# Another order of matmuls in a six-layer transformer block on eight cores, with fixed PSUM banks

### What does this kernel compute?

```python
def _favor_phi(x, omega):
    x = x * D_HEAD ** (-0.25)
    u = jnp.einsum('bhsd,dm->bhsm', x, omega)
    nrm = 0.5 * jnp.sum(x * x, axis=-1, keepdims=True)
    phi = jnp.concatenate([jnp.exp(u - nrm), jnp.exp(-u - nrm)], axis=-1)
    return phi * M_FEAT ** (-0.5)
# causal attention of a layer, in chunks; the states of all chunks before are carried along the 1,024 tokens
num = jnp.einsum('bhcij,bhcjd->bhcid', scores, Vc) + jnp.einsum('bhcim,bhcmd->bhcid', Qc, kv_pre)
den = scores.sum(-1) + jnp.einsum('bhcim,bhcm->bhci', Qc, ks_pre)
out = num / (den[..., None] + ATT_EPS)
# a layer
a = jnp.einsum('bsd,de->bse', a, Wo[l]) + bo[l]
h1 = _layer_norm(out + a, g1[l], be1[l])
y = jax.nn.relu(jnp.einsum('bsd,df->bsf', h1, W1[l]) + bf1[l])
y = jnp.einsum('bsf,fd->bsd', y, W2[l]) + bf2[l]
out = _layer_norm(h1 + y, g2[l], be2[l])
# beside the layers
out_q = int8 product of the row-wise quantised layer norm of x with weight_q, rescaled, + bias
result = x + out + out_q
```

### Which lines change?

TensorE's order in a step becomes: keys and values, both score groups, the value projection, the transpose of the first norm, the head projection, all of feed-up, the quantised product, states, attention, logits, the transpose of the second norm, the output projection, the transposes of the keys, all of feed-down. Feed-down is now that of the unit whose feed-up ran in the same step. Feed-up does its eight matmuls on the high part of its input for all four blocks first and then the four on the low part. The ring of banks is replaced by fixed banks with waits of their own: feed-up block 0 shares X0 with scores and key transposes, block 1 X1 with scores, block 2 G1 with logits, block 3 G2 with feed-down, and the head projection shares G0 with the other logits. ScalarE takes its four relus in one run ahead of the features and the plain query features last. VectorE stores the keys after the statistics of the first norm, and masks the scores directly after the states; its quantising work moves behind the division. GpSimd's calls are reordered likewise, and the last step has an order of its own. Copying the late biases moves from VectorE to ScalarE. The one filler matmul near the end stays in step 24.

```diff
+        bank_of = {"kt": X[:, 0, :], "h0": X[:, 0, :], "h1": X[:, 1, :],
+                   "x0": X[:, 2, :], "z1": X[:, 2, :], "z2": X[:, 2, :], "eT": X[:, 2, :], "e": X[:, 2, :],
+                   "qk": G[0], "l0": G[0], "l1": G[1], "h2": G[1], "h3": G[2], "ff": G[2], "wo": G[3], "v": G[3],
+                   "qk1": G[2], "bias_rest": G[2], "warm": G[0], "ff_last": G[0]}
...
-                to = bank("qk", f)
+                if f > 1:
+                    logits_read(f - 1, 0)
...
+                    ck.wait("relu_ready", f - 2, 4, 3)
                     ck.wait("squares_ready", f, 1, 1)
...
-                to = score_bank("kt", f, f - 1)
+                ck.wait("pw_ready", f - 1, 2, 2)
+                ck.wait("relu_ready", f - 2, 4, 1)
+                to = bank_of["kt"]
                 for g in range(NG):
...
+            def hidden(b, ks):
+
+                ck.wait("h1_dim_ready", b, 2, 1)
+                if b % NB == 0:
+                    pe.wait_ge(s["up_lo_ready"], b // NB + 1)
+                hi, lo = up_hi[:, b // NB % 2, :], up_lo[:, b // NB % 2, :]
+                for k in ks:
+                    if k == 0:
+                        ck.wait("pw_ready", min(b + 1, U - 1), 2, 2)
+                    if k == 2:
+                        logits_read(min(b + 1, U - 1), 1)
+                    if k == 3:
+                        ck.wait("t2_ready", b - 1, 1, 1)
+                        if b == 0:
+                            pe.wait_ge(s["e_bias_ready"], 2)
+                            pe.wait_ge(s["e_masked_ready"], 8)
+                    to, cols = bank_of[f"h{k}"][:, 0:T], slice(k * P, (k + 1) * P)
+                    mm(to, hi[:, cols], h1_hi[:, :], start=True, stop=False)
+                    mm(to, lo[:, cols], h1_hi[:, :], start=False, stop=False)
+                ck.wait("h1_lo_ready", b, 1, 1)
+                for k in ks:
+                    mm(bank_of[f"h{k}"][:, 0:T], hi[:, k * P:(k + 1) * P], h1_lo[:, :], start=False, stop=True)\
+                        .then_inc(s["hidden_ready"], 1)
+
+            def feed_down(b):
+
+                to = bank_of["ff" if b < U - 1 else "ff_last"]
+                if b < U - 1:
+                    ck.wait("relu_ready", b, 4, 4)
+                for k in range(FB):
+                    if b == U - 1:
+                        ck.wait("relu_ready", b, 4, k + 1)
                     for n in range(CH):
-                        last = mm(to[:, n * P:(n + 1) * P], relu[:, k, n * P:(n + 1) * P], weights(c, W_2 + k * P),
+                        last = mm(to[:, n * P:(n + 1) * P], relu[:, k, n * P:(n + 1) * P], weights(b, W_2 + k * P),
                                   start=(k == 0 and n == 0), stop=(k == FB - 1), skip_group_check=True)
-                if half == 1:
-                    last.then_inc(s["ff_down"], 1)
+                last.then_inc(s["ff_down"], 1)
...
             for g in steps:
                 if g.a is not None:
                     keys_values(g.a)
                     scores(g.a, 0)
-                if g.c is not None:
-                    feed_down(g.c, 0)
                 if g.a is not None and g.i > 0:
                     scores(g.a, 1)
-                if g.c is not None and g.c < U - 1:
-                    hidden(g.c, 3)
+                if g.closing:
+                    transpose_z("z1", g.b, z1, "z1_ready", "z1_transposed")
+                    attend_states(g.a)
+                    attend(g.a)
                 if g.f is not None:
                     values_in(g.f)
-                keep_warm("warm_ff", g.i, WARM_FILL.get(g.i, (0, 0))[0])
-                if g.closing:
-                    attend_states(g.a)
-                if g.b is not None:
+                if g.b == U - 1:
+                    logits_read(U - 1, 0)
+                    keep_warm(WARM_LAST)
+                if g.b is not None and not g.closing:
                     transpose_z("z1", g.b, z1, "z1_ready", "z1_transposed")
                 if g.f is not None:
                     project(g.f)
                 if g.i == 0:
                     scores(g.a, 1)
-                if g.c is not None:
-                    feed_down(g.c, 1)
-                if g.closing:
+                if g.b is not None:
+                    hidden(g.b, range(FB))
+                if g.quant(Q_TURN) is not None:
+                    transpose_quantised(g.quant(Q_TURN))
+                if g.quant(Q_PRODUCT) is not None:
+                    multiply_quantised(g.quant(Q_PRODUCT))
+                if g.a is not None and g.i > 0 and not g.closing:
+                    attend_states(g.a)
                     attend(g.a)
-                if g.a is not None and not g.closing:
-                    attend_states(g.a)
-                if g.b is not None:
-                    hidden(g.b, 0)
-                if g.quant(2) is not None:
-                    transpose_quantised(g.quant(2))
-                if g.quant(3) is not None:
-                    multiply_quantised(g.quant(3))
                 if g.f is not None:
                     if g.f == 0:
                         exp_biases(range(0, 1), B, "bias_summed")
                     logits(g.f, 1)
                     logits(g.f, 0)
-                if g.closing:
-                    project_out(g.a)
-                if g.a is not None and not g.closing:
+                if g.i == 0:
+                    attend_states(g.a)
                     attend(g.a)
                 if g.more:
                     transpose_z("z2", g.c, z2, "z2_ready", "z2_transposed")
                 if g.pre is not None:
                     transpose_z("x0", g.pre, z0[:, g.pre, :], "z0_ready", "z0_transposed")
                     if g.pre == 0:
-                        keep_warm("warm_x0", g.i, 1)
-                if g.f is not None:
+                        keep_warm(1)
+                if g.i == 0:
+                    transpose_keys(g.f)
+                if g.a is not None:
+                    project_out(g.a)
+                if g.f is not None and g.i != 0:
                     transpose_keys(g.f)
                 if g.b is not None:
-                    hidden(g.b, 1)
-                    hidden(g.b, 2)
-                if g.a is not None and not g.closing:
-                    project_out(g.a)
-                if g.b == U - 1:
-                    hidden(g.b, 3)
+                    feed_down(g.b)
                 if g.i == 0:
-                    exp_biases(range(1, L), X[:, 2, :], "bias_rest_summed")
-                keep_warm("warm_hidden", g.i, WARM_FILL.get(g.i, (0, 0))[1])
+                    exp_biases(range(1, L), bank_of["bias_rest"], "bias_rest_summed")
...
                     ck.wait("ff_down", g.b - 1, 1, 1)
-                    hide(g.b, 0)
+                    for k in range(FB):
+                        hide(g.b, k)
...
                 if g.f is not None:
                     key_features(g.f, 0)
                     key_features(g.f, 1)
                     masked_features(g.f, 0)
-                if g.b is not None:
-                    hide(g.b, 1)
                 if g.i < 0 and g.pre is not None:
                     copy_input(g.pre)
-                if g.f is not None:
-                    query_features(g.f, 0)
-                    query_features(g.f, 1)
                 if g.f is not None:
                     masked_features(g.f, 1)
                 if g.more:
...
                     add_rest(g.b)
                     ck.wait("t1_ready", g.b, 1, 1)
                     norm_stats(t1, 1, lambda: ck.wait("stats1", g.b, CH, CH), "stats1", "mv1")
-                if g.a is not None:
+                if g.i == 1:
+                    input_stats(g.pre)
+                if g.a is not None and g.a > 1:
+                    store_keys(g.a)
+                if g.b == U - 1:
+                    finish(g.c - 1)
+                if g.closing:
                     add_states(g.a)
-                if g.closing:
                     mask_scores(g.a)
-                if g.i == 1:
-                    exp_biases(range(1, L), X[:, 2, :], "bias_rest_summed")
                 if g.f == 0:
                     store_values(g.f)
-                    exp_biases(range(0, 1), B, "bias_summed")
+                    first_biases()
                 if g.pre is not None and g.pre > 0 and g.a is None:
                     normalise_input(g.pre)
                 if g.b is not None:
@@ -1004,33 +1002,28 @@
                     ck.wait("z1_transposed", g.b - 1, 1, 1)
                     ck.wait("h1_scaled", g.b - 1, 1, 1)
                     normalise(z1, t1, 1, "z1_ready")
+                if g.a is not None and not g.closing:
+                    add_states(g.a)
+                    mask_scores(g.a)
                 if g.pre is not None and g.i > 0:
                     normalise_input(g.pre)
-                if g.quant(0) == 0:
-                    dve.wait_ge(s["quant_loaded"], 64)
```

(138 more changed lines are left out.)

135 lines of the change are left out of this document (43 added, 92 removed).

### What does the profiler show before the change?

The page is one execution under the profiler, slowest core; times in us unless marked ns, Lnnn a source line. Parts: engine busy times, 40 slices in busy tenths (PEclk is TensorE's granted clock), DMA queues, the critical chain, the costliest instruction groups (busy, mean ns, idle before and its releaser), DMA issues.

```text
span 317.5 us, 16734 instructions; the slowest of 8 cores (316.6 to 317.5 us)
## 1 busy us (share of the span) xinstructions
PE 296.5 (93%) x7004; PEld 249.2 (78%) x7004; DVE 240.6 (76%) x755; ACT 223.9 (71%) x546; POOL 223.6 (70%) x383
## 2 busy tenths in 40 slices
PE   6687899999999999999999999999999999999863
PEld 4566688888888888887888887888888888888753
DVE  3679687769888669889669889768678777776785
ACT  3565748788778687687697696687787787786431
POOL 6674558768778768787687696687697587777442
PEclk9999999999999999999999999999999999999998
DMA  5512011011111011021000120110111100000001
GB/s 118 189 32 44 20 33 39 12 30 31 29 37 35 19 28 26 24 47 28 26 27 19 33 48 17 35 27 20 31 36 30 35 4 4 4 2 4 21 1 50
DMA packets 11898, 10.25 MB, mean 32 GB/s; under 512 B 1328, under 2 KB 11568, under 8 KB 11824
## 3 DMA queue, kind: packets, MB, share of 16 engines
q1 hardware_dynamic: 11824, 9.19, 11.4%
HBM read 8.66 MB, written 0.52 MB: 29 GB/s over the span
## 4 chain that ended last, share of the span: by engine, by line
PE 69%; DVE 14%; POOL 8%; issue 5%; ACT 2%; DMA 1%; DVEq 0%; POOLq 0%; ACTq 0%
PE G L561 12%; PE X L469 6%; PE G L423 6%; PE G L390 6%; PE G L426 5%; PE G L521 4%; PE B L497 4%; PE B L485 4%; PE X L541 4%; PE B L509 4%; PE G L394 4%; DVE z L790 4%; PE G L391 3%; PE X L451 3%; PE G L441 3%
## 5 line engine op out<-in xcount | busy, mean ns | idle before, releaser
L705 ACT ACTIVATE qm<-G,e_masked 128x256 f32<-128x256 f32 x192 | 76.6, 515 | 0.0
L711 ACT ACTIVATE relu<-G,vec 128x256 f32<-128x256 f32 x72 | 36.3, 505 | 31.0 <-PE G L394 31.0
L1067 POOL TENSOR_TENSOR vep<-mv,powers 128x2 f32<-128x2 f32 x52 | 10.1, 195 | 63.0 <-DVE mv L785 62.5
L561 PE MATMUL G<-w,relu 128*128 128x128 f32 x384 | 52.7, 281 | 0.0
L561 PEld LDWEIGHTS G<-w,relu 128*128 128x128 f32 x384 | 46.7, 191 | 4.4 <-issue 4.4
L693 ACT ACTIVATE feat<-G,e_bias 128x256 f32<-128x256 f32 x48 | 20.1, 471 | 36.4 <-PE G L426 36.4
L1106 POOL COPY vbd<-vtok 32x256 f32<-32x256 f32 x96 | 40.4, 421 | 6.5 <-DVE vtok L864 2.1
L790 DVE TENSOR_SCALAR z<-t,mv,rstd 128x128 f32<-128x128 f32 x88 | 36.3, 454 | 4.8 <-POOL rstd L1069 3.0
L1069 POOL TENSOR_TENSOR rstd<-vep,powers 128x2 f32<-128x2 f32 x52 | 36.4, 699 | 4.1
L423 PE MATMUL G<-lin,coef 64*128 64x256 f32 x192 | 31.3, 402 | 1.6 <-ACT lin L668 1.4
L469 PE MATMUL X<-qm,feat 64*32 64x128 f32 x1536 | 32.0, 275 | 0.2 <-ACT qm L705 0.2
(11 more groups left out here) (118 smaller groups left out, 783.0 us busy)
## 6 DMA issues: line engine op xcount, KB each, us to landing
r<-in_rows SPq DMA_DIRECT2D x20, 112.0 KB, 2.9
w<-in_weights SPq DMA_DIRECT2D x15, 115.0 KB, 2.1
w<-in_weights SPq DMA_DIRECT2D x10, 115.5 KB, 2.4
w<-in_weights SPq DMA_DIRECT2D x10, 96.0 KB, 2.0
w<-in_weights SPq DMA_DIRECT2D x1, 576.0 KB, 8.8
xin<-in_x SPq DMA_DIRECT2D x4, 128.0 KB, 6.3
result<-x_tok SPq DMA_DIRECT2D x4, 128.0 KB, 1.9
r<-in_rows SPq DMA_DIRECT2D x1, 384.0 KB, 7.8
```

The source lines that it names most:

```text
L561: last = mm(to[:, n * P:(n + 1) * P], relu[:, k, n * P:(n + 1) * P], weights(c, W_2 + k * P), start=(k == 0 and n == 0), stop=(k == FB - 1 ...
L705: act.activation(qm[:, g, e, :], bank_of[("l0", "l1")[g], f][:, 0:T], ACT.Exp, bias=e_masked[:, e, f // NB, g:g + 1]).then_inc(s["q_masked ...
L711: act.activation(relu[:, k, :], bank_of[("h0", "h1", "h2", "h3")[k], b][:, 0:T], ACT.Relu, bias=vec[:, b // NB, V_BF1 + k:V_BF1 + k + 1]). ...
```

### How fast was the old version?

| | |
|---|---|
| measured time, median of 3 | 320.75 us (319.25 to 353.48) |
| span of the profiled execution, slowest core | 317.5 us (the cores: 316.6 to 317.5) |
| PE busy | 296.5 us, 93% |
| weight loads (PEld) busy | 249.2 us, 78% |
| DVE busy | 240.6 us, 76% |
| ACT busy | 223.9 us, 71% |
| POOL busy | 223.6 us, 70% |
| granted TensorE clock | 9 tenths or more in all slices but the last (8) |
| chain that ended last | PE 69%, DVE 14%, POOL 8%, issue 5% |

### What was expected?

TensorE was taken to bound the kernel's middle (busy 79.76 of 80 us), with other loops binding after the change. A gain of 8 us over 20 full steps and about 1 at the end took 320.75 to about 312 us, range 303 to 320.

### Faster or slower?

Run time went up by 3.0%.

The new kernel takes 329.86 us (median of 4, 328.14 to 331.23) beside 320.48 us before: a ratio of 1.0305 with a 95% interval of 1.0259 to 1.0352. It is slower by 3%. The profiled execution has a span of 327.2 us on its slowest core, 9.7 us more than before.

The account below looks back on a forecast made before the run.

Parts of the forecast that it names:

- A gain of 0.2 to 0.6 us a step, 0.4 in the mean, over 20 full steps, 8 us in all: Full steps: the net gain kept after other loops begin to bind, out of a step of 12.2 us.
- about 0.1 us for each of eight fewer changes of matmul kind, 0.8 to 1.1 us a step: TensorE's queue: about 13 changes of matmul kind a step become about 5, each costing about 0.1 us.
- VectorE's loop takes 11.2 us round: VectorE: 8.8 us busy a step, plus waits for two inverse deviations and the output projection, about 11.2 us round.
- the chain of mask, feed-up, attention and logits 11.3 to 11.7: New loop: feed-up waits for VectorE's mask of the scores, with states, attention, logits and projection behind; 11.3 to 11.7 us.
- Some tenths more in the first sixteen steps, for VectorE's work on the quantised product: First sixteen steps: VectorE's work for the quantised product adds some tenths of a us.
- About 1 us gained at the end: End of the kernel: attention no longer waits behind feed-down, which gains about 1 us.
- The way to be slower that was named, one chain 12.6 us round, gave 329 us: Mask, feed-up, attention, logits, projection chained with VectorE's normalisation: 12.6 us instead of 11.5, about 329 us; slower by over 2%: 0.13.

### Why was the prediction wrong?

**The main cause of the slowdown was not in the sum at all: TensorE ran out of instructions.** The prediction put the supply of instructions at nothing. The new order puts the 64 matmuls of the states and the 64 of attention side by side; with their weight loads that is 256 instructions in 1.42 us. In up to every third step TensorE stood still inside attention, for up to 2.3 us, with no engine to wait for. On the slowest core of the new kernel attention and logits took 10.7 us longer than in clean steps, against 1.1 us before: 9.6 us, as much as the whole 9.7 us by which the span grew. Five measurements show the cause:

- All 49 pauses without a releaser and of over 0.15 us, on eight cores, stand at the same place of TensorE's instruction count: the matmul behind them is number 187 or 188 of a block of 256.
- With 172 instructions added at the start, where they do nothing, the pauses moved from steps 2, 5, 8, ... to steps 3, 6, 9, ... and stand at the same place of the count, so the count places them and not the work.
- With the states moved beside attention in the kernel before, pauses of 0.2 to 0.9 us appeared there too; in the kernel before itself 95 blocks end inside attention without one.
- With the key logits put between states and attention the pauses became shorter, 0.8 us at most, though that kernel as a whole took 335.09 us for its new waits between engines.
- With half of attention's matmuls left out, which shortens the run to 192 instructions, the new kernel fell from 329.86 to 315.14 us, 14.7 us for some 8 us of work, and what attention and logits took beyond clean steps fell from 8.1 to some 1.5 us a core; the old order with the same left out took 319.45 us.

**A part of those 9.6 us is the clock behind a pause.** In the worst step of the slowest core TensorE was busy for 0.64 us of a 2 us window and then had a granted clock of 0.50, the lower of its levels of 1.2 and 2.4 GHz; the logits took 3.61 us instead of 1.93. Such falls came on some cores and not on others, so the cores differ (321.8 to 327.2 us), and the slowest one counts.

**A gain of 0.2 to 0.6 us a step, 0.4 in the mean, over 20 full steps, 8 us in all: this term was far too large.** Beside the pauses, the 23 steps of the slowest core became 1.6 us shorter together. Steps 9 to 12, in which three cores have no pause, took 48.3 us on them against 48.7 to 48.8 before: 0.1 us a step. So without any pause the full steps would have given some 2 us (an estimate: 22 steps at 0.1 us) and not 8. Of the 18.7 us between the forecast gain of 9 and the 9.7 lost, 9.6 are the pauses, 6.4 this term, 1.1 a later start and 1.6 the end.

**Behind it stood about 0.1 us for each of eight fewer changes of matmul kind, 0.8 to 1.1 us a step: mis-sized.** The shortest comparable steps fell by 0.33 us, from 11.95 to 11.62, most by less. Joining did pay where it was expected: scores 1.20 to 1.09 us, feed-down 2.07 to 1.88, feed-up 1.97 to 1.53 at best, 0.74 together; in most steps feed-up took 1.55 to 1.9. Half of the 0.74 went back at the new neighbours: the head projection, up to the point where feed-up can begin, 0.80 to 0.95 us, the output projection 0.64 to 0.73, key transposes 0.41 to 0.49, the value projection 0.50 to 0.55. No run tells whether these are short waits or the changes of kind that are left.

**That VectorE's loop takes 11.2 us round, and the chain of mask, feed-up, attention and logits 11.3 to 11.7: not tested.** Most steps without a pause took 11.6 to 12.0 us, at or above the upper end, but TensorE itself was busy for 11.50 of the 11.62 us of one of them, and no wait for the mask shows among the large ones. So these loops didn't set the steps, and the steps say only that they took no more.

**Some tenths more in the first sixteen steps, for VectorE's work on the quantised product: right in size, wrong in cause.** Every fourth step took 12.6 us, because ScalarE copies the next layer's feed-up weights ahead of the first norm's output, and feed-up takes 2.2 us instead of 1.6 or so. With the copy moved back behind the squares feed-up fell to 1.5 us, but GpSimd's subtraction came late, and the step stayed at 12.7 us.

**About 1 us gained at the end: missed, and again with a pause.** The part behind the last keys-and-values matmul took 24.3 us instead of 23.7 on the slowest core. In it TensorE stands still for 0.76 us at feed-up, without a releaser, and runs at a granted clock of 0.50 for 6.8 us around that. With the 172 instructions added no pause stands there, and the same part took 21.5 to 22.9 us, less than before on every core. The part ahead of the first keys-and-values matmul took 15.8 us instead of 14.7; why was not pursued.

**The way to be slower that was named, one chain 12.6 us round, gave 329 us, and the time came to 330, but by another mechanism: that it fits is luck.** Of the steps without a pause only the first and every fourth took 12.6 us or more; the loss came in single pauses.

### What carries over to other kernels?

Count the instructions, not only their time: a stretch of very short matmuls uses instructions at 180 a microsecond, and two such stretches that are harmless apart can starve the engine when they are joined. Grouping like matmuls paid little here: 0.74 us a step at the joints, half of which went back elsewhere, and 0.1 us in whole steps. A pause marked "issue" that comes back in every n-th step, and on other cores in the same steps, is a sign of it. Two checks tell whether the count places it: number the engine's instructions in the trace and see whether the pauses share a place modulo 256, or add some matmuls far ahead and see whether the pauses move.

### What did the runs show of the hardware?

TensorE's instructions come by a DMA queue of their own: 56 packets of 16 KB, 0.92 MB in all, about 2.3 a step. Around the pause of 1.48 us the record of that queue has one packet, which started at 160.8 us and took 0.9 us, while the pause ran from 161.75 to 163.23: the matmuls went on some 1.5 us after the packet's own end. In all 49 pauses TensorE went on 2.2 to 3.4 us after a packet had started, 2.5 in the mean. The Trainium skill, in "Runtime: NRT & Kernel Launch", section "Instruction fetch mechanics", says that an engine's instruction memory is refilled in blocks of 16 KiB, 256 instructions each; the trace's packets and the place of the pauses in the count agree with that. The same section calls the cost of passing a block's end "mostly hidden"; here no block's end of the kernel before shows a pause of over 0.15 us, and those of the new one show up to 2.3 us, and the measurement decides.

A pause goes with a packet that starts late. Ahead of the 36 ends in attention that have a pause it started 1.8 to 4.4 us after the end of the block before, ahead of the 28 others 0.4 to 2.7 us. At the same end in step 11 it started after 3.2 us on two cores, and TensorE paused 1.48 and 1.69 us; on three others it started after 0.4 to 0.5 us, and there was no pause. What sets that start is open: no run here told it apart.

The pauses went with how fast the run ahead of them was. With 256 instructions in 1.42 us they reached 2.3 us, with 272 in about 2.5 us 0.8 us, and with 192 in 1.1 us, followed by long matmuls, they were gone inside the run, with up to 1.4 us left at the first logits behind it. Why the same 256 instructions paused for up to 2.3 us in the new order and only for 0.9 us in the order before is open.
